# Sliding-window attention: softmax groups of eight heads in place of four, and the bias wait moved from the score matmul to VectorE

**Trace summary.** The page is one execution under the profiler, slowest core; times in us unless marked ns, Lnnn a source line. Parts: engine busy times, 40 slices in busy tenths (PEclk is TensorE's granted clock), DMA queues, the critical chain, the costliest instruction groups (busy, mean ns, idle before and its releaser), DMA issues.

```text
span 2376.2 us, 22849 instructions; the slowest of 8 cores (2352.6 to 2376.2 us)
## 1 busy us (share of the span) xinstructions
PE 1360.2 (57%) x8242; PEld 785.0 (33%) x8242; DVE 672.0 (28%) x1348; ACT 482.6 (20%) x902; POOL 188.1 (8%) x208
## 2 busy tenths in 40 slices
PE   3965969989235565444412656544446971259810
PEld 2644846558112222222201223222223331224310
DVE  1000210002334343444433343444441015430033
ACT  0110001110532121221254121212221112211222
POOL 2221112210210000000021000000000110001000
PEclk9987979999655555555555555555556985579955
DMA  6999879988100000000000000000004772327533
GB/s 82 102 116 101 104 93 101 130 104 100 21 0 10 9 10 1 9 10 9 9 9 1 9 9 1 9 10 9 10 1 54 71 89 106 134 31 68 52 141 124
DMA packets 279806, 122.21 MB, mean 51 GB/s; under 512 B 236946, under 2 KB 273938, under 8 KB 275602
## 3 DMA queue, kind: packets, MB, share of 16 engines
q0 software_dynamic: 237168, 74.49, 31.0%
q1 hardware_dynamic: 42530, 46.27, 6.2%
HBM read 174.26 MB, written 20.97 MB: 82 GB/s over the span
## 4 chain that ended last, share of the span: by engine, by line
PE 47%; DVE 17%; DMA 15%; ACT 11%; issue 8%; DVEq 1%; SPq 0%; ACTq 0%; POOL 0%; POOLq 0%
PE psO L650 8%; PE psPT L627 7%; PE psS L449 7%; DVE abf L634 5%; ACT abf L602 5%; PE psO L511 5%; DVE psS L594 4%; PE psO L990 4%; PE psS L480 3%; PE psS L582 3%; PE psO L765 3%; DMA abf<-wv 3%; DMA abf<-wq 3%; DMA af<-x 2%; PE psS L586 2%
## 5 line engine op out<-in xcount | busy, mean ns | idle before, releaser
L627 PE MATMUL psPT<-abf 128*128 128x128 bf16 x1280 | 181.4, 307 | 203.2 <-DVE abf L621 203.2
L650 PE MATMUL psO<-abf 128*64 128x128 bf16 x1280 | 182.0, 307 | 190.7 <-DVE abf L634 190.7
L602 ACT ACTIVATE abf<-psS 128x640 bf16<-128x640 f32 x256 | 180.0, 703 | 521.3 <-DVE psS L594 521.3
L594 DVE SCALAR_TENSOR_TENSOR psS<-psS,af 128x640 f32<-128x640 f32 x256 | 206.4, 830 | 216.3 <-PE psS L590 216.3
L582 PE MATMUL psS<-abf 64*128 64x512 bf16 x256 | 132.8, 593 | 234.4 <-POOL af L379 136.5
L634 DVE COPY abf<-psPT 128x640 bf16<-128x640 bf16 x256 | 125.8, 491 | 313.5 <-PE psPT L627 313.5
L650 PEld LDWEIGHTS psO<-abf 128*64 128x64 bf16 x1280 | 127.8, 161 | 251.4 <-issue 251.4
L627 PEld LDWEIGHTS psPT<-abf 128*128 128x128 bf16 x1280 | 115.5, 133 | 258.6 <-issue 258.6
L511 PE MATMUL psO<-abf 128*128 128x256 bf16 x1536 | 173.8, 277 | 30.8 <-DMA abf<-wv 30.3
L519 DVE CAST abf<-psO 128x256 bf16<-128x256 f32 x96 | 40.7, 424 | 496.9 <-PE psO L511 496.9
L449 PE MATMUL psS<-abf 128*128 128x256 bf16 (+1 forms) x1024 | 171.1, 331 | 8.8 <-DMA abf<-wk 8.8
(11 more groups left out here) (115 smaller groups left out, 1097.0 us busy)
## 6 DMA issues: line engine op xcount, KB each, us to landing
abf<-wk POOLq DMA_DIRECT2D x32, 512.0 KB, 8.2
abf<-wq POOLq DMA_DIRECT2D x32, 512.0 KB, 9.2
abf<-wv POOLq DMA_DIRECT2D x16, 1024.0 KB, 10.3
abf<-qscr SPq DMA_DIRECT2D x16, 512.0 KB, 4.2
af<-x SPq DMA_DIRECT2D x8, 1024.0 KB, 6.9
abf<-wo POOLq DMA_DIRECT2D x16, 512.0 KB, 7.5
y1scr<-af SPq DMA_DIRECT2D x8, 1024.0 KB, 4.9
af<-y1scr SPq DMA_DIRECT2D x8, 1024.0 KB, 6.7
```

What stands on the lines that cost most here:

```text
L594: tok_t = OP("V", lambda v, sb=sb, hh=hh: v.scalar_tensor_tensor(out=psap(psS[sb], 0, [[1, 640]]), in0=psap(psS[sb], 0, [[1, 640]]), scala ...
L602: tok_e = OP("S", lambda s, sb=sb, h=h, k=k: s.activation(pbuf[k][:, :], psap(psS[sb], 0, [[1, 640]]), ACT.Exp, scale=-1.0, accum_out=dsum ...
L627: tok_tp = OP("T", lambda t, k2=k2, i5=i5, ptb=ptb: t.transpose(psap(psPT[ptb], i5 * 128, [[1, 128]]), pbuf[k2][:, i5 * 128:(i5 + 1) * 128 ...
L650: ins = t.matmul(psap(psO[ob], slot * 128, [[1, 128]], row0=orow, nrows=64), vT[vch][:, h2 * 64:(h2 + 1) * 64], ptsb[ptb][:, i5 * 128:(i5 ...
```

**Old kernel.**

- median of 3 runs: 2373.36 us (2369.12 to 2382.05)
- the profiled execution's own time: 2377.82 us
- its span, slowest core (all cores): 2376.2 us (2352.6 to 2376.2)
- busy PE / DVE / ACT / POOL: 57% / 28% / 20% / 8%
- attention, first half: about 678 to 1205 us
- bias tiles of the second half: about 1205 to 1278 us
- attention, second half: about 1278 to 1776 us
- granted TensorE clock in attention: 0.50 of full speed

**Task.**

```python
scores = jnp.einsum('bnqhd,bnkhd->bhnqk', qb, kc) * scale
scores = scores + bias[None, :, None]
scores = jnp.where(mask[None, None], scores, -1e+30)
...
m = jnp.maximum(scores.max(axis=-1), s)
p = jnp.exp(scores - m[..., None])
denom = p.sum(axis=-1) + jnp.exp(s - m)
out = jnp.einsum('bhnqk,bnkhd->bnqhd', p, vc)
out = out / denom.transpose(0, 2, 3, 1)[..., None]
return out.reshape(B, T, H * D) @ Wo
```

**Modification.** The reciprocals, and the scale, transpose, copy and value product that follow them, now run once for every eight heads in place of every four. The wait for a head's bias tile is taken off the score matmul, which does not read the bias, and put on the VectorE instruction that does.

```diff
@@ -573,7 +573,7 @@
-                        mm_deps = [tok_q, psS_free[sb], btoks[hh], t_ones, t_mrb] + \
+                        mm_deps = [tok_q, psS_free[sb], t_ones, t_mrb] + \
                             (kT_done if (half, n, qc) == (0, 0, 0) else [])
...
@@ -595,7 +595,8 @@
                             out=psap(psS[sb], 0, [[1, 640]]),
                             in0=psap(psS[sb], 0, [[1, 640]]),
                             scalar=-1.0, in1=bneg[hh][:, :],
-                            op0=ALU.mult, op1=ALU.add), deps=[tok_s], tick=True)
+                            op0=ALU.mult, op1=ALU.add),
+                            deps=[tok_s, btoks[hh]], tick=True)
...
@@ -606,16 +607,16 @@
-                        if hh % 4 == 3:
-                            h0 = h - 3
-                            gs = slice(h0, h0 + 4)
+                        if hh % 8 == 7:
+                            h0 = h - 7
+                            gs = slice(h0, h0 + 8)
...
-                            for hh2 in range(hh - 3, hh + 1):
+                            for hh2 in range(hh - 7, hh + 1):
```

**After the run.** Change in run time: -2.8%.

The changed kernel takes 2310.34 us (median of 10 runs) against 2378.43 us for the kernel before beside it. The ratio is 0.9722, 95% interval [0.9698, 0.9745]; on the 2373.36 us from which the forecast started that is 2307 us, or 66 us less.

A forecast was written before the change was run, and what follows sets the result against it. The prediction took a chain of short steps in attention to set the pace, with no engine full. Joins saved 16 x 2.25 + 16 x 1.91 = 67 us, the moved wait about nothing: 2373 - 67 = 2306 us, range 2292 to 2326.

The forecast's parts named there:

- The joins: In attention, 16 turns between scores and apply go for each n, at 2.25 us (n=0) and 1.91 us (n=1): 67 us.
- The size of a group of eight: In attention, a group of eight takes 32.29 us with n=0 (two of four: 34.54) and 29.35 with n=1 (31.26).
- What a join consists of: Turn from scores to apply and back in attention: last STT, exp, sum, reciprocal, first transpose; 2.25 or 1.91 us each.
- The moved bias wait: Bias wait moved from score matmul to STT: about nothing, as VectorE runs in program order without idle time there.
- The way to the other side: In attention, 128 score pairs each 0.6 us slower, from exp buffers or clock: 77 us back, about 2383 us; slower 0.02.

**Why the prediction was right.**

A group of heads has a score part (score matmul, VectorE's scalar_tensor_tensor with the bias, in short STT, and exp, two heads at a time) and an apply part (scale, transpose, copy out of PSUM, value product, head after head). A turn, or join, is the passage of all engines from the first to the second and back, once per group. The tokens are in two blocks, and the scores of the first (n=0) have a mask matmul more than those of the second (n=1).

**The joins: right, in place and size.** The forecast was that a group of eight saves one turn of all engines from scores to apply and back, 2.25 us with n=0 and 1.91 us with n=1, 32 times, 67 us in all. Attention got shorter by 65.7 us (1125.4 to 1059.7 us, first STT to last copy), and the kernel by 66 us (ratio 0.9722 of 2373.36 us). With the grouping alone, and the bias wait left where it was, it took 2309.83 us, the same. Groups of two, forecast by the same two numbers at 2506 us, took 2508.19 us. In the traces 64 joins more made attention 131.2 us longer and 32 fewer made it 65.7 us shorter, 2.05 us for each either way. So between groups of two and of eight the cost of a join does not depend on the size of the group, and the time is linear in their number: 128 joins, 64, and 32.

**The size of a group of eight: right to 1%.** Put together from a group of four, four more heads of the apply part and two more pairs of scores it was 32.29 us (n=0) and 29.35 us (n=1). The trace after shows 32.60 and 29.40 us from STT to STT in the groups looked at, and 32.33 and 29.40 us from one sum of denominators to the next in most groups (8 of 14 with n=0, the other six 32.6 to 33.0). The steps inside kept their lengths: 2.10 us for a head of the apply part, 3.30 us for a pair of scores with n=0.

**What a join consists of: named too narrowly.** The forecast listed the way forward (last STT, exp, sum, reciprocal, first transpose) and named the return only in passing. Two runs took it apart. Running the sum and reciprocal twice at the end of each group of eight cost 18.1 us in attention, so the smaller number of these operations is at most some 19 of the 66 us. Putting the next two heads' score matmuls ahead of the apply part gave 2266.08 us (ratio 0.9554) in groups of four and 2265.82 us (0.9539) in groups of eight: the group's size stopped mattering. Such matmuls fit all but 0.11 us (n=0) in TensorE's idle time before the first transpose (3.15 us in the trace of before), and with them ready VectorE's first STT follows the last copy by 0.41 us in place of 2.75. So the main cause of the gain is that on TensorE's queue the next scores stood behind the last value product, and VectorE sat idle 2.25 us (n=0) or 1.60 us (n=1) until that product and the scores were done, once per group; the change halves the number of these waits.

The two crossings of a turn do not simply add up. These are VectorE's rows of the kernel before, in groups of four (first copy of a group, first STT of the next), and then those with the scores put ahead (last STT of a group, its first copy):

```profile
859.89 0.49 DVE L634 COPY abf<-psPT 128x640 bf16<-128x640 bf16 x1 [0.94 <-PE psPT L627]
...
868.94 0.83 DVE L594 SCALAR_TENSOR_TENSOR psS<-psS,af 128x640 f32<-128x640 f32 x1 [2.25 <-PE psS L590]
```

```profile
861.82 0.83 DVE L610 SCALAR_TENSOR_TENSOR psS<-psS,af 128x640 f32<-128x640 f32 x1 [0.25 <-PE psS L588]
...
865.77 0.49 DVE L653 COPY abf<-psPT 128x640 bf16<-128x640 bf16 x1 [1.06 <-PE psPT L646]
```

With n=0 the way forward, last STT to first copy, was 3.84 us before (856.05 to 859.89), and the way back, last copy to first STT, 2.75 us (866.19 to 868.94): 6.59 together. But in a larger group other steps would stand in their place, one head of the apply part (2.10 us) and the step from one pair of scores to the next (3.31 - 1.07 = 2.24 us), 4.34 together; the rest is the 2.25 us. With the scores ahead the way forward was 3.95 us (861.82 to 865.77) and the way back 0.41, which is 4.36, and the rest is nil. Reckoned so, the way forward costs about what it replaces, and the way back was the excess. What the runs show is that without the wait on the way back next to nothing of a turn's price is left (a group of eight and two of four then differ by 0.1 us); no run shortened the way forward instead. What is added to the way forward still counts in full, as the second sum and reciprocal did.

**The moved bias wait: right.** It was forecast to bring about nothing. Alone it gave a ratio of 1.0015 [0.9965, 1.0064]. Scores then start at 1204.30 us in place of 1211.84, but the STT that reads them still stands behind sixteen bias tiles in VectorE's queue. By the order of the queues it should matter where scores are put ahead of a group's transposes: at the end of the first half the wait would then hold TensorE's queue, and those transposes with it. No run put scores ahead with the wait left on the matmul.

**The way to the other side did not come about.** The forecast had put it at score pairs that slow by 0.6 us in longer runs, on full exp buffers or on the clock. A pair with n=0 stayed at 3.30 us, and the granted clock stayed at 0.5, the lower of TensorE's two levels (1.2 GHz), through attention in every run.

The Trainium skill, VectorE: DVE Perf Modes, Rules for kernel authors, advises for chained VectorE operations to minimize their count rather than their semaphores. The trace adds the price of two small ones: a sum and a reciprocal on 128x4 elements, busy 0.16 and 0.18 us, held the queue for 0.61 us. But fewer operations alone, 32 x 0.61 = 19.5 us, are under a third of the 66 us measured. The Trainium skill, Perfetto Trace Analysis, Optimization Strategy, says of kernels with several regimes that interleaving these may help besides tuning within each. Here the regimes are score and apply parts of under 20 us each, and interleaving just two heads of one with the other gave 0.9554 of the time before.

**What to carry to other kernels.**

When in-order engines alternate between two kinds of work, write the period of one group as (steps x length) plus a rest. The rest is the price of a turn, and the gain of larger groups is that rest times the number of turns that go; here this held for groups of two, four and eight. Then look which engine ends last at the turn: if its next input needs only buffers that are already free, put the producer of that input ahead of the other part; here this gave 106 us (ratio 0.9554 of 2373 us) where doubling the group gave 66, and left next to nothing for the group's size. When an idle gap is closed, list what another engine did in it: the ScalarE copy that had been free took back 20 us.

**What the runs showed of the hardware that was not expected.**

The exp with an accumulated sum leaves a second ScalarE instruction (ACTIVATION_READ_ACCUMULATOR, 0.19 us) behind each exp, and the sum of the denominators waits for it: VectorE is idle 0.99 us before the sum in nearly all groups. In 3 of 64 groups before and 2 of 32 after it was 1.27 or 1.34 us. In the one at 850.18 the last exp began 1.20 us after its STT in place of 0.93, with no other work in the way. The group of eight that took 32.60 us from STT to STT starts from that one; from sum to sum (852.28 to 884.60) the same group took 32.32 us, against the 32.29 put together from the groups of four. What decides when an exp starts late was not settled.
